# Loads of x issued before the roundings on ScalarE, and two subtractions later on VectorE, in a Strassen feed-forward kernel

## The chip, the cores and the metric

The kernel runs on one core of a Trainium2 chip. A core has five engines with queues of their own: TensorE (PE; its weight loads are shown as PEld), VectorE (DVE), ScalarE (ACT), GpSimd (POOL) and SyncE (SP, which here only issues DMAs). They meet through semaphores. The metric is the time on the device in microseconds, a median of several runs.

## The reference

`x` is 64 x 64 x 1024, float32. Each batch entry picks one of 16 matrices of 64 x 64; its product with x goes through a feed-forward layer of 1024 x 1024 with a bias-free matrix `W_up`, and a rank-8 correction of the expert (one of four) with the highest score is added, then x itself.

```python
W = weights[condition]
y = jnp.einsum('bct,bcd->bdt', x, W)
logits = y_flat @ gate_w.T + expert_bias
one_hot = jax.nn.one_hot(jnp.argmax(logits, axis=-1), E)
base_out = jnp.einsum('bth,oh->bto', y, W_up)
z = jnp.einsum('nh,erh->ner', y_flat, lora_A)
d = jnp.einsum('ner,ehr->neh', z, lora_B) * SCALE
out = x + base_out + jnp.einsum('neh,ne->nh', d, one_hot)
```

## The kernel before

The 64 entries form 16 blocks (`q` = 0 to 15) of two tiles (`t` = 0, 1) of 128 rows by 1024 columns. Even blocks use the slots 0 and 1 of `x_sb`, odd blocks the slots 2 and 3 (`par`). The result is added onto x in `x_sb` itself and stored from there, in halves of 512 columns, so a slot can be loaded for block q+1 only when block q-1 has been stored from it. `stored[t]` counts 16 for each finished store of tile t, 32 for a whole tile.

The big product is a Strassen scheme of two by two quadrants. Its operands of a block are a11, a12, a21, a22 (the turned y of tile 0 and 1, left and right half) and the sums s1 to s4, which GpSimd forms (`add_s1` to `add_s4`). Each operand is split in a high and a low part for the fp32r format: ScalarE rounds it (`round_s1` and so on, all through `round_operand`, line 546), VectorE subtracts the rounded value from the full one (`low_operand`, line 292), and TensorE multiplies three combinations of high and low (`multiply`, 24 or 12 matmuls, line 883). In odd blocks one of the seven products is itself split into seven small ones (`quarter`, 6 matmuls, line 1087), named q1 to q7: their sums are formed on GpSimd (line 505), rounded on ScalarE (`round_quarter`, line 715), their low parts taken on VectorE (`low_quarter`, line 1478) and their results added onto x by `drain` (line 1515).

Blocks 0 and 1 are written out; then come seven pairs of an even and an odd block, of which the first and the last are written out and the five between run in a loop of hardware. The functions `one` (block 1), `even` and `odd` of each engine give the order of its work. The order of each queue is that of the code:

- TensorE, even block: a11, a12, s2, the turn of z of tile 0, s1, a low-rank addition, s3, y of the next block, s4 with the turn of z of tile 1, low-rank additions. Odd block: a11, q2, a12, q1, q5, s2, q3, q6, s1, turn of z, q7, low-rank addition, s3, q4, y of the next block, s4 and so on.
- VectorE, even block: `after_p1` (a score and an eviction), low s2, low s1, score and route of tile 0, low s3, low s4, evictions. Odd block: low q5, `after_p1`, drain q2, low s2, low s1, score, drain q1, low q6, drain q5, low q3, and then what the change moves.
- SyncE stores each half when its last addition is done, and loads the 64 x 64 matrices. In odd blocks it also loads the second tile of the next block itself.
- ScalarE has the roundings, two small moves of z, and loads of x by DMA (`load_x`, lines 534 to 537). A load first waits on ScalarE for `stored[t]` to reach `32 * (q - 1)`, and what stands behind it waits with it.

The route is six small instructions of VectorE (lines 1239 to 1270) that pick the expert and build z; `turn_z` on TensorE waits for it.

Of the kernel before, what the change touches and what calls it, by code (L numbers as in the profile page):

```python
# [5 lines left out]
def adaln_ffn_kernel(  # L6
# [63 lines left out]
    with ctx:  # L70
        def sb(name, shape, dt):
            return ctx.enter_context(nc.sbuf_tensor(name, shape, dt))
# [53 lines left out]
        a21 = sb("a21", [P, BANK], fp32)  # L126
# [92 lines left out]
        def sums(g, n):  # L219
            return 4 * g + SUM_AT[n]  # L220
# [35 lines left out]
        def by_k(ap):  # L256
            return ap.rearrange("q (k n) -> q k n", n=P)
# [32 lines left out]
        def low_operand(eng, op, src, q):  # L290
            eng.wait_ge(high[op], q + 1)
            eng.tensor_tensor(hl[op][:, 1, :, :], by_k(src[:, :]), hl[op][:, 0, :, :].bitcast(fp32), ALU.subtract)\  # L292
               .then_inc(low[op], 1)
# [232 lines left out]
        def _(act):  # L526
# [7 lines left out]
            def load_x(q, par, t):  # L534

                act.wait_ge(stored[t], 32 * (q - 1))
                act.dma_start(x_sb[:, 2 * par + t, :], x_pairs[2 * q + t]).then_inc(x_loaded[2 * par + t], 16)
# [5 lines left out]
            def round_operand(op, src, q, used):  # L543
                if used:
                    act.wait_ge(product_done[op], q)
                act.activation(hl[op][:, 0, :, :], src[:, :].rearrange("q (k n) -> q k n", n=P), ACT.Copy)\  # L546
                   .then_inc(high[op], 1)

            def round_a11(q, used):
                act.wait_ge(y_summed, 4 * q + 1)  # L550
                round_operand("a11", a11, q, used)
# [9 lines left out]
            def round_s1(q, used):  # L561
                act.wait_ge(s1_added, q + 1)
                round_operand("s1", s1_sum, q, used)

            def round_s2(q, used):
                act.wait_ge(s2_added, q + 1)
                round_operand("s2", s2_sum, q, used)

            def round_s4(q, used):
                act.wait_ge(s4_added, q + 1)  # L570
                round_operand("s4", a12, q, used)

            def round_s3(q, used):
                act.wait_ge(s3_added, q + 1)
                round_operand("s3", a21, q, used)
# [44 lines left out]
            def move_z(q, par, t, bank):  # L620
                act.wait_ge(z_turned, 2 * q + t + 1)
                if not (isinstance(q, int) and q == 0):
                    act.wait_ge(delta22 if t else delta12, q)
                act.activation(z_t[t][:, :], bank[:, 0:P], ACT.Copy).then_inc(z_ready, 1)
# [94 lines left out]
                act.activation(fine_weight(n, 0), FINE_SUM[n], ACT.Copy).then_inc(fine_high, 1)  # L719

            def one(q):
                round_s1(q, True)
                round_s2(q, True)
                round_s4(q, True)
                round_s3(q, True)
                load_x(q + 1, 0, 0)
                load_x(q + 1, 0, 1)
                move_z(q, 1, 0, bank_c[:, 0, :])
                round_a11(q + 1, True)
                round_a12(q + 1, True)  # L730
                move_z(q, 1, 1, chains[0][:, 1, :])

            def even(q, g):
                round_s1(q, True)
                round_s2(q, True)
                round_s3(q, True)
                round_s4(q, True)
                load_x(q + 1, 1, 0)
                load_x(q + 1, 1, 1)
                round_even_a22(q, g)  # L740
                if isinstance(g, int) and g == 0:
                    round_fine(5)
                    round_fine(7)
                move_z(q, 0, 0, bank_c[:, 0, :])
                if isinstance(g, int) and g == 0:
                    act.wait_ge(product_done["a22"], 2)
                    act.wait_ge(rebuilt, 4)
                    round_fine(6)
                    round_fine(4)
                round_a11(q + 1, True)  # L750
                round_a12(q + 1, True)
                move_z(q, 0, 1, chains[1][:, 1, :])

            def odd(q, g, closing):
                round_s1(q, True)
                if isinstance(g, int) and g == 0:
                    act.wait_ge(fine_low, 4)
                round_quarter(5, g)
                round_s2(q, True)
                round_quarter(6, g)  # L760
                round_quarter(3, g)
                round_quarter(7, g)
                round_s4(q, True)
                round_s3(q, True)
                round_odd_a22(q, g)
                if not closing:
                    load_x(q + 1, 0, 0)
                move_z(q, 1, 0, y_ps[:, 1, :])
                if not closing:
                    round_a11(q + 1, True)  # L770
                    round_a12(q + 1, True)
                move_z(q, 1, 1, chains[0][:, 1, :])
# [415 lines left out]
        def _(dve):  # L1188
# [119 lines left out]
            def after_p6(q, par):  # L1308
                dve.wait_ge(product_done["s2"], q + 1)
                add_pair(chains[par], par, 0, 1).then_inc(u2_out, 1)  # L1310

            def after_p5(q, par):
                dve.wait_ge(product_done["s1"], q + 1)
                dve.wait_ge(u2_out, q + 1)
                add_bank(bank_b, par, 0, 1).then_inc(p5_out, 1)
# [160 lines left out]
            def low_quarter(n, g):  # L1476
                dve.wait_ge(quarter_high, sums(g, n))
                dve.tensor_tensor(hl_q[n][:, 1, :, :], two(QUARTER_SUM[n]), hl_q[n][:, 0, :, :].bitcast(fp32),
                                  ALU.subtract).then_inc(quarter_low, 1)
# [37 lines left out]
            def odd(q, g, closing):  # L1517
                low_quarter(5, g)
                after_p1(q, 1)
                dve.wait_ge(c21_out, q)  # L1520
                drain(2, g, bank_b, 1, 0, 0)
                low_operand(dve, "s2", s2_sum, q)
                if not closing:
                    low_operand(dve, "s1", s1_sum, q)
                score_p2(q, 1)
                drain(1, g, bank_c, 1, 0, 2)
                low_quarter(6, g)
                drain(5, g, bank_b, 3, 1, 0)
                low_quarter(3, g)
                if closing:  # L1530
                    route(q, 1, 0)
                    low_operand(dve, "s4", a12, q)
                    after_p6(q, 1)
                    drain(3, g, bank_b, 1, 1, 0)
                    drain(6, g, bank_c, 1, 1, 3)
                    low_operand(dve, "s3", a21, q)
                    low_quarter(7, g)
                    low_operand(dve, "s1", s1_sum, q)
                    low_odd_a22(g)
                    after_delta11(q, 1)  # L1540
                    add_columns(q, 0).then_inc(c12_left, 1)
                    after_p7(q, 1)
                    route(q, 1, 1)
                    drain(7, g, bank_c, 3, 1, 5)
                    dve.wait_ge(c12_left, 1)
                    after_p5(q, 1)
                    drain(4, g, bank_c, 3, 0, 0)
                    dve.wait_ge(quarter_out, quarters(g, 4))
                    after_delta21(q, 1)
                    after_delta22(q, 1)  # L1550
                    add_columns(q, 1).then_inc(c12_out, 1)
                    return
                low_quarter(7, g)
                low_operand(dve, "s3", a21, q)
                drain(3, g, bank_b, 1, 1, 0)
                drain(6, g, bank_c, 1, 1, 3)
                route(q, 1, 0)
                after_p6(q, 1)
                low_operand(dve, "s4", a12, q)
                after_p5(q, 1)  # L1560
                drain(7, g, bank_c, 3, 1, 5)
                low_odd_a22(g)
                after_delta11(q, 1)
                score_p7(q, 1)
                route(q, 1, 1)
                drain(4, g, bank_c, 3, 0, 0)
                add_p7(q, 1)
                turn_first_tile(q + 1, chains[0])
                low_operand(dve, "a11", a11, q + 1)
                turn_second_tile(q + 1, a22_even)  # L1570
                low_operand(dve, "a12", a12, q + 1)
                dve.wait_ge(quarter_out, quarters(g, 4))
                after_delta21(q, 1)
                after_delta12(q, 1)
                after_delta22(q, 1)
# [34 lines left out]
```

## Time and profile before

| | us |
|---|---|
| median of 3 runs | 400.69 (400.65 to 401.14) |
| the profiled execution | 400.69 |
| its span | 398.9 |
| TensorE busy | 392.9 (99%) |
| VectorE busy | 314.5 (79%) |
| GpSimd busy | 139.9 (35%) |
| ScalarE busy | 114.7 (29%) |

The span is the time from the first to the last instruction of the program; about 1.8 us of the execution lie around it. An engine's busy time is the union of its instructions; instructions of one engine overlap a little at their ends, so the distance from one start to the next is often shorter than the duration. All times in rows are microseconds from the start of the span.

### The profile page before, as it was taken

Reading aid. Unit: us, or ns where it says so; the run is one execution under the profiler, and the core shown is the slowest. Engines: PE = TensorE matmul, PEld = TensorE weight load, DVE = VectorE, ACT = ScalarE, POOL = GpSimd, SP = SyncE. Lnnn points to the kernel's source line nnn. Section 1 sums busy time; section 2 is a strip of 40 time slices with the busy share of each in tenths; the row PEclk is TensorE's granted clock in tenths of the full one; section 3 lists DMA queues with packets and bytes.
Section 4 is the critical chain, followed back from the end, with each engine's and each line's share of the span. In section 5 each row is a group of like instructions: output and inputs, shape, how many; then the busy total and the mean of one; then the engine's idle time right before and its main releaser. Section 6 shows DMA issues by size and latency. Waiting matters only on the chain.

```text
span 398.9 us, 9766 instructions
## 1 busy us (share of the span) xinstructions
PE 392.9 (99%) x3451; PEld 359.5 (90%) x3451; DVE 314.5 (79%) x719; ACT 114.7 (29%) x226; POOL 139.9 (35%) x121
## 2 busy tenths in 40 slices
PE   7999999999999999999999999999999999999997
PEld 7899998989989899898989899898998989898996
DVE  4899678989886886869878698767868688786885
ACT  5996211433122140223213131131402223030420
POOL 1687202528123170504505072140804135050620
PEclk9999999999999999999999999999999999999999
DMA  7920230411315024231223213150142302223102
GB/s 255 362 59 2 108 118 28 144 76 60 133 42 179 29 76 145 79 138 48 75 94 110 107 56 115 46 191 26 59 158 79 120 33 97 105 93 119 55 31 102
DMA packets 20993, 39.39 MB, mean 99 GB/s; under 512 B 7494, under 2 KB 7750, under 8 KB 20970
## 3 DMA queue, kind: packets, MB, share of 16 engines
q1 hardware_dynamic: 17600, 27.40, 19.0%
q10 hardware_dynamic: 3370, 11.69, 8.6%
q8 instruction: 14, 0.23, 0.3%
q14 instruction: 9, 0.07, 0.1%
HBM read 22.30 MB, written 16.78 MB: 98 GB/s over the span
## 4 chain that ended last, share of the span: by engine, by line
PE 96%; DMA 1%; SPq 1%; ACT 1%; issue 0%; DVE 0%
PE bank_y L883 23%; PE bank_x L883 23%; PE bank_b L883 11%; PE bank_c L934 10%; PE bank_c L1087 5%; PE bank_b L1087 4%; PE y_ps L792 3%; PE bank_x L861 2%; PE bank_x L792 2%; PE bank_y L792 2%; PE bank_c L883 1%; DMA cond_pair<-in_L_cond_weights_dram 1%; PE bank_x L889 1%; PE bank_b L889 1%; PE bank_y L889 1%; PE bank_c L889 1%
## 5 line engine op out<-in xcount | busy, mean ns | idle before, releaser
L546 ACT ACTIVATE hl_a<-a 128x512 fp32r<-128x512 f32 x34 | 21.5, 633 | 105.0 <-DVE a L1414 102.5
L883 PE MATMUL bank_x<-w_a,hl_a 128*128 128x256 f32 (+1 forms) x384 | 51.2, 289 | 0.0
L883 PE MATMUL bank_y<-w_s,hl_s 128*128 128x292 f32 (+1 forms) x384 | 50.9, 288 | 0.0
L883 PEld LDWEIGHTS bank_x<-w_a,hl_a 128*128 128x128 f32 x384 | 49.3, 188 | 0.8 <-issue 0.3
L307 POOL TENSOR_TENSOR s_sum<-a 128x512 f32<-128x512 f32 x9 | 14.0, 1559 | 101.1 <-DVE a L1414 98.0
L883 PEld LDWEIGHTS bank_y<-w_s,hl_s 128*128 128x128 f32 x384 | 49.3, 188 | 0.1
L883 PE MATMUL bank_y<-w_a,hl_a 128*128 128x292 f32 x360 | 47.7, 288 | 0.0
L883 PE MATMUL bank_b<-w_s,hl_s 128*128 128x512 f32 x192 | 47.6, 397 | 0.0
L883 PEld LDWEIGHTS bank_y<-w_a,hl_a 128*128 128x128 f32 x360 | 46.6, 188 | 0.3
L307 POOL TENSOR_TENSOR s_sum<-a,a_even 128x512 f32<-128x512 f32 x7 | 11.5, 1636 | 98.4 <-DVE a_even L1414 98.4
L883 PE MATMUL bank_x<-w_s,hl_s 128*128 128x292 f32 x336 | 44.7, 289 | 0.0
L934 PE MATMUL bank_c<-w_s,hl_s 128*128 128x512 f32 x168 | 44.1, 409 | 0.0
L883 PEld LDWEIGHTS bank_x<-w_s,hl_s 128*128 128x128 f32 x336 | 43.0, 188 | 0.1
L883 PEld LDWEIGHTS bank_b<-w_s,hl_s 128*128 128x128 f32 x192 | 34.9, 188 | 6.7
L934 PEld LDWEIGHTS bank_c<-w_s,hl_s 128*128 128x128 f32 x168 | 29.4, 188 | 11.9 <-issue 5.8
L1288 DVE TENSOR_TENSOR x_sb<-bank_b,x_sb 128x512 f32<-128x512 f32 x32 | 21.8, 682 | 19.2 <-PE bank_b L883 16.4
L292 DVE TENSOR_TENSOR hl_s<-s_sum,hl_s 128x512 fp32r<-128x512 f32 x30 | 35.4, 1217 | 0.8 <-ACT hl_s L546 0.8
L546 ACT ACTIVATE hl_s<-s_sum 128x512 fp32r<-128x512 f32 x32 | 20.2, 633 | 48.1 <-POOL s_sum L307 38.2
L546 ACT ACTIVATE hl_s<-a 128x512 fp32r<-128x512 f32 x32 | 19.5, 628 | 34.1 <-POOL a L315 23.4
L1284 DVE TENSOR_TENSOR x_sb<-bank_y,x_sb 128x512 f32<-128x512 f32 x40 | 27.1, 679 | 1.2 <-PE bank_y L883 1.1
L1284 DVE TENSOR_TENSOR x_sb<-bank_x,x_sb 128x512 f32<-128x512 f32 x40 | 27.0, 676 | 0.3
L320 POOL TENSOR_TENSOR a<-a,s_sum 128x512 f32<-128x512 f32 x16 | 24.1, 1508 | 7.6 <-DVE hl_a L292 7.0
(199 smaller groups left out, 656.0 us busy)
## 6 DMA issues: line engine op xcount, KB each, us to landing
out_dram<-x_sb SPq DMA_DIRECT2D x63, 256.0 KB, 2.0
x_sb<-in_x_dram ACTq DMA_DIRECT2D x22, 512.0 KB, 3.8
x_sb<-in_x_dram SPq DMA_DIRECT2D x10, 512.0 KB, 3.3
w_raw<-in_L_ffn_W_up_dram SPq DMA_DIRECT2D x8, 512.0 KB, 5.8
cond_pair<-in_L_cond_weights_dram SPq DMA_DIRECT2D x64, 16.0 KB, 2.0
out_dram<-x_sb SPq DMA_DIRECT2D x2, 128.0 KB, 1.9
router_sb<-in_L_ffn_lora_A_dram ACTq DMA_DIRECT2D x1, 128.0 KB
lora_b_sb<-in_L_ffn_lora_B_dram SPq DMA_DIRECT2D x1, 128.0 KB, 5.2
```

The lines of the kernel that those rows point to most:

```text
L292: eng.tensor_tensor(hl[op][:, 1, :, :], by_k(src[:, :]), hl[op][:, 0, :, :].bitcast(fp32), ALU.subtract)\
L307: eng.tensor_tensor(s1_sum[:, :], a21[:, :], second[:, :], ALU.add).then_inc(s1_added, 1)
L320: eng.tensor_tensor(a12[:, :], a12[:, :], s2_sum[:, :], ALU.subtract).then_inc(s4_added, 1)
L546: act.activation(hl[op][:, 0, :, :], src[:, :].rearrange("q (k n) -> q k n", n=P), ACT.Copy)\
L792: mm = pe.matmul(bank[j * STRIP:(j + 1) * STRIP, b, d * QUARTER:(d + 1) * QUARTER], cond_pair[rows, 2 * par + t, at:at + STRIP], strips(x_ ...
L861: mm = pe.matmul(dst, hl[op][:, a, k, :], w_of[op][:, b, k, cols], start=(fresh and k == 0 and a + b == 0), stop=(k == KH - 1 and a == 1), ...
L883: mm = pe.matmul(dst, hl[op][:, a, k, :], w[:, b, k, cols], start=(fresh and k == 0 and a + b == 0), stop=(k == KH - 1 and a == 1), skip_g ...
L889: return pe.matmul(dst, z_t[t][:, :], src, start=False, stop=True, skip_group_check=True)
L934: mm = pe.matmul(bank_c[:, 0, :], hl["s4"][:, a, k, :], w_of["s4"][:, b, k, 0:BANK], start=(k == 0 and a + b == 0), stop=(k == KH - 1 and ...
L1087: mm = pe.matmul(bank[:, 0, 0:QUARTER], left[:, a, k, :], right[:, b, k, :], start=(fresh and k == 0 and a + b == 0), stop=(k == 1 and a = ...
L1284: return dve.tensor_tensor(wide(x_part(par, t, half)), bank[:, :, 0:QUARTER], wide(x_part(par, t, half)), ALU.add)
L1288: return dve.tensor_tensor(x_part(par, t, half), bank[:, 0, :], x_part(par, t, half), ALU.add)
```

## The change

On ScalarE, `one` and `even` issue the first load of the next block's x ahead of `round_s1` and the second one behind the second rounding; `odd` issues its load ahead of `round_s1` too. On VectorE, the low part of q7 and that of s3 go, in odd blocks but the last, from ahead of the drains of q3 and q6 to behind `after_p6`, around the low part of s4.

```diff
             def one(q):
+                load_x(q + 1, 0, 0)
                 round_s1(q, True)
                 round_s2(q, True)
+                load_x(q + 1, 0, 1)
                 round_s4(q, True)
                 round_s3(q, True)
-                load_x(q + 1, 0, 0)
-                load_x(q + 1, 0, 1)
...
             def even(q, g):
+                load_x(q + 1, 1, 0)
                 round_s1(q, True)
                 round_s2(q, True)
+                load_x(q + 1, 1, 1)
                 round_s3(q, True)
                 round_s4(q, True)
-                load_x(q + 1, 1, 0)
-                load_x(q + 1, 1, 1)
...
             def odd(q, g, closing):
+                if not closing:
+                    load_x(q + 1, 0, 0)
                 round_s1(q, True)
...
                 round_odd_a22(q, g)
-                if not closing:
-                    load_x(q + 1, 0, 0)
                 move_z(q, 1, 0, y_ps[:, 1, :])
...
-                low_quarter(7, g)
-                low_operand(dve, "s3", a21, q)
                 drain(3, g, bank_b, 1, 1, 0)
                 drain(6, g, bank_c, 1, 1, 3)
                 route(q, 1, 0)
                 after_p6(q, 1)
+                low_quarter(7, g)
                 low_operand(dve, "s4", a12, q)
+                low_operand(dve, "s3", a21, q)
                 after_p5(q, 1)
```

ScalarE's queue in the odd block of the first pair, before. `hl_s` is the split s operand, `hl_q` that of a quarter; the first row here is the last move of z of the even block, and the load stands near the end:

```order
L624 ACTIVATE z_t<-bank_y 128x128
L546 ACTIVATE hl_s<-s_sum 128x512
L715 ACTIVATE hl_q<-q_sum 128x256
L546 ACTIVATE hl_s<-s_sum 128x512
L715 ACTIVATE hl_q<-q_sum 128x256
L715 ACTIVATE hl_q<-a_even 128x256 x2
L546 ACTIVATE hl_s<-a 128x512 x2
L711 ACTIVATE hl_a<-a 128x256
L537 DMA x_sb<-in_x_dram 128x1024
```

The same piece of ScalarE's queue in the changed kernel:

```order
L624 ACTIVATE z_t<-bank_y 128x128
L537 DMA x_sb<-in_x_dram 128x1024
L546 ACTIVATE hl_s<-s_sum 128x512
L715 ACTIVATE hl_q<-q_sum 128x256
L546 ACTIVATE hl_s<-s_sum 128x512
L715 ACTIVATE hl_q<-q_sum 128x256
L715 ACTIVATE hl_q<-a_even 128x256 x2
L546 ACTIVATE hl_s<-a 128x512 x2
L711 ACTIVATE hl_a<-a 128x256
```

The load, with its wait, has moved ahead of the nine roundings of the block.

VectorE's queue in the odd block of the first pair, before, from the low part of quarter 3 on (`a_even` holds the sums of quarters 3 and 7; the rows L1239 to L1270 are the route, L1284 is `after_p6`):

```order
L1478 TENSOR_TENSOR hl_q<-a_even,hl_q 128x256 x2
L292 TENSOR_TENSOR hl_s<-a,hl_s 128x512
L1515 TENSOR_TENSOR x_sb<-bank_b,x_sb 128x256
L1515 TENSOR_TENSOR x_sb<-bank_c,x_sb 128x256
L1239 TENSOR_REDUCE best<-bank_x 128x1
L1243 SCALAR_TENSOR_TENSOR ranks<-bank_x,best,rank_w 128x4
L1249 TENSOR_REDUCE first<-ranks 128x1
L1253 SCALAR_TENSOR_TENSOR bank_x<-ranks,first,bank_x 128x32
L1266 CAST z_parts<-bank_x 128x2x32
L1270 TENSOR_TENSOR z_parts<-bank_x,z_parts 128x2x32
L1284 TENSOR_TENSOR x_sb<-bank_y,x_sb 128x512
L292 TENSOR_TENSOR hl_s<-a,hl_s 128x512
```

and in the changed kernel:

```order
L1478 TENSOR_TENSOR hl_q<-a_even,hl_q 128x256
L1515 TENSOR_TENSOR x_sb<-bank_b,x_sb 128x256
L1515 TENSOR_TENSOR x_sb<-bank_c,x_sb 128x256
L1239 TENSOR_REDUCE best<-bank_x 128x1
L1243 SCALAR_TENSOR_TENSOR ranks<-bank_x,best,rank_w 128x4
L1249 TENSOR_REDUCE first<-ranks 128x1
L1253 SCALAR_TENSOR_TENSOR bank_x<-ranks,first,bank_x 128x32
L1266 CAST z_parts<-bank_x 128x2x32
L1270 TENSOR_TENSOR z_parts<-bank_x,z_parts 128x2x32
L1284 TENSOR_TENSOR x_sb<-bank_y,x_sb 128x512
L1478 TENSOR_TENSOR hl_q<-a_even,hl_q 128x256
L292 TENSOR_TENSOR hl_s<-a,hl_s 128x512 x2
```

Of the three low parts that stood ahead of the drain of quarter 3, only quarter 3's own is left there; that of quarter 7 now stands behind `after_p6`, and that of s3 behind that of s4.

## Rows read from the trace of the kernel before

**Rows 1.** The page: engine totals, and TensorE's granted clock in 40 slices.
```profile
PE 392.9 (99%) x3451; PEld 359.5 (90%) x3451; DVE 314.5 (79%) x719; ACT 114.7 (29%) x226; POOL 139.9 (35%) x121
...
PEclk9999999999999999999999999999999999999999
```

**Rows 2.** ScalarE in order of time (start, us, instruction, idle before), 171 and 187 us.
```profile
170.75 0.55 ACTq L537 DMA_DIRECT2D x_sb<-in_x_dram  x1
171.50 0.63 ACT L707 ACTIVATE hl_a<-a_even 128x512 fp32r<-128x512 f32 x1 [0.46 <-issue]
...
187.36 0.42 ACT L715 ACTIVATE hl_q<-q_sum 128x256 fp32r<-128x256 f32 x1
```

**Rows 3.** SyncE's stores of tile 0 in order of time, and from issue to landing.
```profile
165.61 0.34 SPq L367 DMA_DIRECT2D out_dram<-x_sb  x1
...
187.44 0.33 SPq L367 DMA_DIRECT2D out_dram<-x_sb  x1
...
DMA to landing us min/median/max: 2.0/2.0/2.0
```

**Rows 4.** GpSimd in order of time, even and odd block.
```profile
166.86 1.29 POOL L320 TENSOR_TENSOR a<-a,s_sum 128x512 f32<-128x512 f32 x1
168.12 1.74 POOL L315 TENSOR_TENSOR a<-a 128x512 f32<-128x512 f32 x1
...
188.53 0.92 POOL L505 TENSOR_TENSOR q_sum<-q_sum,a_even 128x256 f32<-128x256 f32 x1
189.53 0.74 POOL L505 TENSOR_TENSOR a_even<-a_even,q_sum 128x256 f32<-128x256 f32 x1
```

**Rows 5.** VectorE in order of time, low parts of s2 and s1, even block.
```profile
167.90 0.81 DVE L292 TENSOR_TENSOR hl_s<-s_sum,hl_s 128x512 fp32r<-128x512 f32 x1
...
168.63 1.77 DVE L292 TENSOR_TENSOR hl_s<-s_sum,hl_s 128x512 fp32r<-128x512 f32 x1
```

**Rows 6.** VectorE in order of time, odd block.
```profile
187.81 1.05 DVE L1478 TENSOR_TENSOR hl_q<-q_sum,hl_q 128x256 fp32r<-128x256 f32 x1 [0.54 <-ACT hl_q L715]
...
189.48 0.41 DVE L1515 TENSOR_TENSOR x_sb<-bank_b,x_sb 128x256 f32<-128x256 f32 x1
...
189.81 1.01 DVE L292 TENSOR_TENSOR hl_s<-s_sum,hl_s 128x512 fp32r<-128x512 f32 x1
...
199.93 0.68 DVE L292 TENSOR_TENSOR hl_s<-a,hl_s 128x512 fp32r<-128x512 f32 x1
```

**Rows 7.** TensorE in order of time, even and odd block.
```profile
170.01 3.19 PE L883 MATMUL bank_x<-w_s,hl_s 128*128 128x292 f32 x24
173.03 0.27 PE L898 MATMUL bank_c<-ident,z_parts 128*128 128x128 f32 x1
...
192.30 0.88 PE L1087 MATMUL bank_b<-w_q,hl_q 128*128 128x256 f32 x6
193.02 3.18 PE L883 MATMUL bank_y<-w_s,hl_s 128*128 128x292 f32 x24
...
200.30 0.96 PE L1087 MATMUL bank_c<-w_q,hl_q 128*128 128x256 f32 x6
...
201.33 3.19 PE L883 MATMUL bank_y<-w_s,hl_s 128*128 128x292 f32 x24
```

**Rows 8.** In order of time, first pair: SyncE's stores, TensorE, VectorE.
```profile
72.07 1.32 SPq L367 DMA_DIRECT2D out_dram<-x_sb  x3
...
75.51 3.25 PE L883 MATMUL bank_x<-w_s,hl_s 128*128 128x292 f32 x24
78.77 0.30 PE L898 MATMUL bank_c<-ident,z_parts 128*128 128x128 f32 x1
...
101.52 0.41 DVE L1478 TENSOR_TENSOR hl_q<-a_even,hl_q 128x256 fp32r<-128x256 f32 x1
...
102.05 0.30 PEld L1087 LDWEIGHTS bank_b<-w_a,hl_q 128*128 128x128 f32 x2 [0.28 <-issue]
...
102.08 0.36 PE L1087 MATMUL bank_b<-w_a,hl_q 128*128 128x256 f32 x1
```

## The prediction, made before the changed kernel ran

> **What bounds the kernel now.** I read the engine totals first. TensorE is busy for 392.9 of 398.9 us, at the full granted clock in every slice [rows 1], so there is nothing to win but some 6 us, most of them at the two ends. A change of order on other engines can only do harm or little: it does harm if it hands TensorE an operand later than TensorE is ready for it. So the reading is one of slack, block by block. Between 120 and 354 us two blocks (an even and an odd one) repeat every 46.8 us; I take the pair from 163.9 to 210.7 us for all steady pairs. The run that was profiled took 400.69 us, which is also the median, and its span is 398.9 us; the 1.8 us around the span are kept.
>
> **Part 1: the loads of x on ScalarE.** The change removes no load and adds none: of the 22 loads on ScalarE, 14 (one in block 1, in each of 7 even and in each of 6 odd blocks) now stand ahead of the rounding of s1, and 8 between the second and the third rounding of block 1 and of the even blocks. GpSimd's and SyncE's queues keep their order. A load is two things: a wait until the tile of the block before has been stored, and an issue. Before, it stood behind all the roundings, when the store had long landed. Now it stands ahead of `round_s1`, and everything behind it on ScalarE waits with it: the rounding of s1 and s2, in odd blocks also those of all quarter sums. VectorE waits for these roundings, TensorE for VectorE.
>
> When does the store land? In the even block the second half of tile 0 of the block before is issued at 165.61 and lands 2.0 us later, at 167.6; in the odd block it is issued at 187.44 and lands at 189.45 [rows 3]. What ScalarE needs after that: its issue of a load and the next rounding after it stand 0.75 us apart in the even block now (170.75 to 171.50) [rows 2]; without the second wait, about 0.7 us from landing to the first rounding. I take 0.7, with 0.5 and 1.0 as its ends.
>
> *Even block, steady (6 of them).* round_s1 starts at 165.61 + 2.0 + 0.7 = 168.3. The next rounding follows 0.6 later, takes 0.63 (the row at 171.50) [rows 2], and ends at 169.55. The low part of s2 on VectorE was begun at 167.90 and will begin at 169.6. Would it be held by GpSimd? The row for this: the low part of s1 took 1.77 us, from 168.63 to 170.40, and its end lies 0.54 behind the end of the GpSimd instruction that ran from 168.12 to 169.86 [rows 4, 5]. That GpSimd instruction took 1.74, the one before it 1.29; the first lost its time to VectorE. With VectorE idle both take 1.29, so GpSimd is done at 169.4 and the low part of s2 takes the undisturbed 0.68 [rows 6], to 170.28. From such an end to the product that waits for it pass 0.15 us (low part of quarter 3 101.52 + 0.41 = 101.93, its product 102.08) [rows 8]. So the s2 product begins at 170.43, where it began at 170.01 [rows 7]: 0.42 us lost, six times, 2.5 us. Behind it the low part of s1 ends at 170.9 instead of 170.40 [rows 5], 0.5 late, and with it the route of VectorE; TensorE's turn of z at 173.03 [rows 7], which waits for the route, is itself 0.42 late: under 0.1 at the worst, and I take nothing. The second load of the even block waits for two more stores; three leave within 1.32 us (the row of the first pair [rows 8]), so the last lands near 169.0, while GpSimd forms s3 only by 169.4: nothing.
>
> *Even block of the first pair.* There VectorE was later, and so is the store: issued at 72.07 [rows 8]. 72.07 + 2.0 + 0.7 = 74.8 for s1, 76.0 for the end of s2's rounding, 76.75 for its low part, 76.9 for the product, which began at 75.51 [rows 8]: 1.4 us. It gives 0.24 back: the turn of z came at 78.77, 3.26 after the product's start, while the same product steadily takes 3.02 (170.01 to 173.03) [rows 7, 8]; that wait is gone when the product itself is late. 1.15 us.
>
> *Odd block (6 with a load).* round_s1 starts at 187.44 + 2.0 + 0.7 = 190.15, the rounding of quarter sum 5 at 190.75, where it was 187.36 [rows 2]; it ends at 191.15. VectorE's queue stands with the low part of quarter 5 at its head: 191.2 where it was 187.81 [rows 6]. GpSimd meanwhile: quarter 6 from 188.53 without its wait for VectorE, 0.74 each for three quarters (0.92 with the wait) [rows 4] to 190.75, then s4 1.29 to 192.0. The low part that arrives at 191.2 waits for that and ends 0.3 after, at 192.3. From the end of this low part to the end of the eviction `drain(2)` passed 189.89 - 188.86 = 1.03 [rows 6]: now 193.3. Quarter 5 on TensorE may start 0.15 later, 193.45, and takes 0.72 (192.30 to 193.02) [rows 7], so s2 not before 194.17. By the other way: GpSimd's s3 starts when VectorE lets go at 192.3, ends 1.15 later at 193.45, the low part of s2 ends 0.55 after that at 194.0, the product starts at 194.15. Both say 194.17 against 193.02 [rows 7]: 1.15 us. Without any hold by GpSimd it would be 191.6, 192.65, 193.3 and 193.45, a loss of 0.4. After s2 VectorE is free of GpSimd and catches up: low s1 (0.68), the score (0.2), two evictions and the low parts of 6 and 3 (four times 0.41) [rows 6, 8] end by 196.5; quarter 3 on TensorE is due at 194.17 + 3.02 = 197.2.
>
> The store's landing and the hold by GpSimd each have a rule, and neither is used in the sum. The Trainium skill, DMA: Bandwidth & Descriptors, section "Anatomy of one DMA", fits a transfer issued by GpSimd as 2.0 us plus its bytes over 436 GB/s, which is 2.6 us for 256 KB where the row here has 2.0 for a store that SyncE issues; by the page each of the 13 waits would be 0.6 longer and the result near 421 us; the row decides. On the hold by GpSimd the Trainium skill, SBUF — State Buffer, section "Who interferes with whom", says that the later of the two engines is blocked fully, not slowed; a low part that runs at half speed beside GpSimd would give about 1.05 in place of 1.15 us per odd block, 0.6 us in all; that the 1.77 us row ends 0.54 behind GpSimd's agrees with the page.
>
> **Part 2: two low parts on VectorE in odd blocks.** The low part of quarter 7 and that of s3 move behind the evictions of quarters 3 and 6, the route and the eviction `after_p6`. The evictions ahead of which they stood wait for TensorE's quarters 3 and 6 anyway, so the route does not start earlier for their going. Now the low part of 7 takes the place of the 199.93 row [rows 6]: 199.93 to 200.34 (0.41 [rows 8]), plus 0.15, 200.49; TensorE begins this quarter at 200.30 [rows 7]. 0.17 us lost, if I leave 0.02 off for reading errors. Then 0.33 and 0.6 on, the low part of s3 runs 200.87 to 201.55 and its product may start at 201.70; it was 201.33 [rows 7], now 201.50 by the first loss. 0.19 more. Together 0.36 us in each of six blocks; what follows (after_p5, drain 7, the odd low part, after_delta11) starts at 201.5 and holds three instructions of 0.68 and two of 0.41, so it ends by 204.4, and the next thing VectorE waits for is the end of the s3 product, 201.70 + 3.02 = 204.72: just covered. No hold by GpSimd there: it is done by then. From below this part could cost nothing, if product 7 hid its wait, and gains nothing, since nothing starts earlier by it; from above 0.7, each of the two waits at twice its size.
>
> **The sum.** Six odd blocks: 1.15 + 0.36 = 1.51, 9.0 us, less 0.25 once, since in the first pair quarter 3 already waits (its weights come at 102.05 after 0.28 idle [rows 8]) and VectorE's delay there is covered: 8.8. Even blocks 2.5 + 1.15 = 3.65. Block 1: its loads wait for stores of block 0 at a point where the s1 low part comes much later, nothing. Together 12.4 us, 413.1 us. The low end: odd 0.4 + 0.2, even 0.2, first 0.9, gives 3.6 + 1.2 + 0.9 = 5.7, 406.4; it needs every guess on its good side at once, and the range stops at 408.5, where about half of the holds fall away. The high end: the hand-back takes 1.0 in place of 0.7 in 13 blocks, 3.9 more, 417.
>
> **Rivals.** (a) The wait at the loads is hidden and only part 2 costs: 6 x 0.36 = 2.2, 402.9 us. It would need the low parts of s2 to have more room than their delay. In the odd block this low part ended at 189.81 + 1.01 = 190.82 [rows 6], 2.05 before the last moment (193.02 - 0.15), and the roundings come 3.4 later; in the even block at 167.90 + 0.81 = 168.71 [rows 5], 1.15 before it, for a delay of 1.7. 5%. (b) The waits add up: the store's landing slips because loads and stores now meet, by 0.6 us or more per block, 13 x 0.6 = 7.8, 421 us. For it speaks that stores of tile 1 and loads of tile 0 are now under way together; against it, that the load comes only after the very store that is waited for, whose 2.0 us [rows 3] it can't touch. 8%. The time by the page on DMA, named above, would be this one. (c) The other side: no new wait at all, and the small waits of the first pair (0.24 and 0.25) go, 400.2 us. It decides at the landing: it would have to be at 164.8 at the latest to leave round_s1 in its place, before the store is even issued at 165.61. 2% for it, and 2% for a time within 0.2%. (d) Milder holds, between (a) and the forecast, 404 to 408.5: 3%. The forecast, 408.5 to 417, holds 80%. A difference of 0.2% (0.8 us) is about what the measurement can tell from none. Slower by more than that: 96%; within that 2%, faster 2%.
>
> **What would show it.** In the changed profile the rounding of s1 stands 2 to 3 us later in even blocks and over 3 us in odd ones, directly behind a load; the s2 product begins 0.4 us after the end of a12 in even blocks; in odd blocks quarter 5 and s2 together begin 1.15 us late, and TensorE waits for VectorE at quarter 7 and at s3 by 0.2 us each; the pair takes 46.8 + 1.9 = 48.7 us instead of 46.8; the clock stays at its full level, as in every slice now [rows 1]. The forecast is wrong if the first rounding comes under 0.5 us after the landing, if GpSimd is done before low quarter 5 arrives, or if the pair's period is under 48 us.

## The result and the profile after

The changed kernel takes 413.72 us (413.23 to 413.93, 4 runs) where the kernel before takes 400.87 (400.65 to 401.14, 4 runs): a ratio of 1.032, 95% interval 1.030 to 1.034. The profiled execution of the changed kernel took 414.89 us with a span of 413.1, 1.2 us above the median; what most of that 1.2 may be is told below.

The page of the changed kernel, engine totals, granted clock and the chain that ended last:

```profile
PE 397.9 (96%) x3451; PEld 360.7 (87%) x3451; DVE 296.9 (72%) x719; ACT 109.6 (27%) x226; POOL 130.8 (32%) x121
...
PEclk9999999999999999999999999999999999999999
...
PE 66%; DVE 15%; issue 7%; DMA 7%; ACT 2%; ACTq 1%; SPq 1%; DVEq 0%
```

TensorE does the same 3451 matmuls at the same clock [rows 1]. VectorE and GpSimd are even less busy than before, by 17.6 and 9.1 us, though nothing was taken from them: what vanished is time in which one held the other. The chain tells the rest: it runs through DMA, ScalarE and VectorE, where TensorE was 96% of it before. The same line on the page of the kernel before:

```profile
PE 96%; DMA 1%; SPq 1%; ACT 1%; issue 0%; DVE 0%
```

Who waited for whom, TensorE of the changed kernel:

```profile
PE bank_b L1087 <- DVE x_sb L1515: 5.8, 6, 1.0
PE bank_x L883 <- DVE hl_s L292: 2.8, 4, 1.2
```

Six waits for an eviction (L1515, `drain` of quarter 2) are the six odd blocks: five of 1.0 us, and 0.6 in the first pair. Four waits for the low part of s2 are in even blocks: two of 1.2 us (first pair, first of the loop) and two of 0.2. Shorter waits are not in this view; they show in the distance between starts.

The block lengths. TensorE in order of time, the first products (a11) of an even block, of the odd one and of the next even one, in the kernel before:

```profile
163.87 3.28 PE L883 MATMUL bank_x<-w_a,hl_a 128*128 128x292 f32 x24
...
184.83 3.18 PE L883 MATMUL bank_y<-w_a,hl_a 128*128 128x292 f32 x24
```

and in the changed kernel:

```profile
169.34 3.28 PE L883 MATMUL bank_x<-w_a,hl_a 128*128 128x292 f32 x24
...
190.57 3.18 PE L883 MATMUL bank_y<-w_a,hl_a 128*128 128x292 f32 x24
...
218.20 0.99 PE L883 MATMUL bank_x<-w_a,hl_a 128*128 128x292 f32 x6
```

The even block is 20.96 long before and 21.23 after, the odd one 25.90 (the next a11 of before starts at 210.73) and 27.63. Over the whole profiled execution:

| blocks | before, us each | after, us each | difference, all |
|---|---|---|---|
| start to the a11 of block 1 | 45.77 | 46.11 | 0.3 |
| block 1 | 23.59 | 23.58 | 0.0 |
| even, first pair | 21.25 | 22.30 | 1.05 |
| even, first of the loop | 20.86 | 22.29 | 1.43 |
| even, other 5 | 20.85 to 20.96 | 21.21 to 21.32 | 1.9 |
| odd, first pair | 26.44 | 27.34 | 0.9 |
| odd, other 5 | 25.90 to 25.96 | 27.62 to 27.72 | 8.6 |
| last odd block to the end | 26.85 | 26.87 | 0.0 |

The sum is 14.2, the difference of the two spans. One row stands out: the first even block of the loop lost 1.43 where its five sisters lost 0.4. In it the store that the load waits for landed late (the view of the store's line, in the changed kernel):

```profile
L367 SPq DMA_DIRECT2D out_dram<-x_sb x1: 332/332/332, 121.0 to 121.0; - x1
...
  ACT hl_s L546: 6.3, 1
...
DMA to landing us min/median/max: 3.1/3.1/3.1
```

3.1 us in place of 2.0, and the view names who waited: the rounding of s1. The block's loss is larger by about the same microsecond, which would be most of the profiled execution's 1.2 us above the median; the landings of the other executions are not on record. A store's landing time was of no account before; now its scatter goes into the kernel's time.

The DMA queues from 121.0 to 122.6 show a transfer of 16 KB beside this store, on a queue of its own, which began at 121.64:

```profile
q8 instruction: 1, 0.02, 3.4%
```

Other late stores have one too: in the changed kernel those issued at 111.62 (landed after 4.1 us, such a transfer at 112.57) and at 134.39 (3.5 us, at 135.40), and in the kernel before one issued at 130.67 (4.3 us, at 131.67). ScalarE waited for none of these three. But one store, issued at 48.15 in block 1, landed after 4.6 us without it. That this traffic delays a landing is therefore a likely reading and not shown; that such landings also occur in the kernel before is.

**The even block.** ScalarE in order of time, changed kernel:

```profile
173.22 0.34 ACTq L537 DMA_DIRECT2D x_sb<-in_x_dram  x1
173.66 1.16 ACT L546 ACTIVATE hl_s<-s_sum 128x512 fp32r<-128x512 f32 x2 [5.32 <-DMA out_dram<-x_sb]
174.48 0.34 ACTq L537 DMA_DIRECT2D x_sb<-in_x_dram  x1
174.92 1.15 ACT L546 ACTIVATE hl_s<-a 128x512 fp32r<-128x512 f32 x2
```

The two roundings of `s_sum` are s1 and s2, and the profile itself says that ScalarE idled 5.32 us for a DMA out of `x_sb`. The store is issued at 171.03 and lands at 173.0; the load goes out at 173.22, the first rounding 0.63 after the landing. VectorE, GpSimd and TensorE of the same block:

```profile
174.85 1.29 DVE L292 TENSOR_TENSOR hl_s<-s_sum,hl_s 128x512 fp32r<-128x512 f32 x2 [1.40 <-ACT hl_s L546]
```

```profile
172.28 1.30 POOL L320 TENSOR_TENSOR a<-a,s_sum 128x512 f32<-128x512 f32 x1
173.53 1.31 POOL L315 TENSOR_TENSOR a<-a 128x512 f32<-128x512 f32 x1
```

```profile
172.46 3.18 PE L883 MATMUL bank_y<-w_a,hl_a 128*128 128x292 f32 x24
175.69 3.26 PE L883 MATMUL bank_x<-w_s,hl_s 128*128 128x292 f32 x24
178.78 0.27 PE L898 MATMUL bank_c<-ident,z_parts 128*128 128x128 f32 x1
```

GpSimd's second instruction takes 1.31 where it took 1.74 [rows 4], and the two low parts together 1.29, so nothing is held. The s2 product starts 3.23 after a12 in place of 3.02, and lasts 3.09 to the next start in place of 3.02.

Where those 0.07 lie can be read from the first instructions of the product. Weight loads (PEld) and matmuls of s2, kernel before:

```profile
169.89 0.31 PEld L883 LDWEIGHTS bank_x<-w_s,hl_s 128*128 128x128 f32 x2
170.01 0.42 PE L883 MATMUL bank_x<-w_s,hl_s 128*128 128x292 f32 x2
```

and changed kernel:

```profile
175.66 0.19 PEld L883 LDWEIGHTS bank_x<-w_s,hl_s 128*128 128x128 f32 x1 [0.24 <-issue]
175.69 0.37 PE L883 MATMUL bank_x<-w_s,hl_s 128*128 128x292 f32 x1
175.90 0.41 PE L883 MATMUL bank_x<-w_s,hl_s 128*128 128x256 f32 x2
```

Before, the first weight load began 0.12 ahead of its matmul, under the last matmul of a12. Now it begins only 0.03 ahead, and from the first matmul to the second pass 0.21 us in place of 0.13. From the second matmul on the distances are the old ones.

**The odd block.** ScalarE, VectorE, GpSimd and TensorE in order of time, changed kernel:

```profile
195.38 0.35 ACTq L537 DMA_DIRECT2D x_sb<-in_x_dram  x1
195.83 0.63 ACT L546 ACTIVATE hl_s<-s_sum 128x512 fp32r<-128x512 f32 x1 [6.17 <-DMA out_dram<-x_sb]
196.37 0.40 ACT L715 ACTIVATE hl_q<-q_sum 128x256 fp32r<-128x256 f32 x1
```

```profile
196.81 1.26 DVE L1478 TENSOR_TENSOR hl_q<-q_sum,hl_q 128x256 fp32r<-128x256 f32 x1 [3.78 <-ACT hl_q L715]
...
198.70 0.41 DVE L1515 TENSOR_TENSOR x_sb<-bank_b,x_sb 128x256 f32<-128x256 f32 x1
199.03 1.32 DVE L292 TENSOR_TENSOR hl_s<-s_sum,hl_s 128x512 fp32r<-128x512 f32 x2
```

```profile
196.49 1.30 POOL L320 TENSOR_TENSOR a<-a,s_sum 128x512 f32<-128x512 f32 x1
197.74 1.46 POOL L315 TENSOR_TENSOR a<-a 128x512 f32<-128x512 f32 x1
```

```profile
199.24 0.97 PE L1087 MATMUL bank_b<-w_q,hl_q 128*128 128x256 f32 x6 [1.03 <-DVE x_sb L1515]
200.05 3.19 PE L883 MATMUL bank_y<-w_s,hl_s 128*128 128x292 f32 x24
...
204.51 2.99 PE L883 MATMUL bank_b<-w_s,hl_s 128*128 128x512 f32 x12
207.34 0.27 PE L898 MATMUL y_ps<-ident,z_parts 128*128 128x128 f32 x1
207.44 0.98 PE L1087 MATMUL bank_c<-w_q,hl_q 128*128 128x256 f32 x6
...
208.74 3.25 PE L883 MATMUL bank_y<-w_s,hl_s 128*128 128x292 f32 x24
```

The low part of quarter 5 reaches VectorE at 196.81, 0.32 after GpSimd has begun s4, and ends at 198.07, 0.28 after GpSimd's 197.79. The eviction of quarter 2 stands behind it and ends at 199.11; quarter 5 starts at 199.24. From a11 on, s2 starts 9.48 in place of 8.19 after it: 1.29 us. Quarter 7 starts 2.93 after s1 in place of 2.83, s3 1.30 after quarter 7 in place of 1.03.

### The profile page after: what moved, and what is told of

It is laid out like the page before. It is cut to its first block, busy times and chain, and to the rows that moved or that the text cites. A ratio compares the mean times of both kernels' runs of the same rounds, so it can differ in the third digit from the quotient of the medians.

```text
span 413.1 us, 9756 instructions
## 1 busy us (share of the span) xinstructions
PE 397.9 (96%) x3451; PEld 360.7 (87%) x3451; DVE 296.9 (72%) x719; ACT 109.6 (27%) x226; POOL 130.8 (32%) x121
## 3 DMA queue, kind: packets, MB, share of 16 engines
HBM read 22.30 MB, written 16.78 MB: 95 GB/s over the span
## 4 chain that ended last, share of the span: by engine, by line
PE 66%; DVE 15%; issue 7%; DMA 7%; ACT 2%; ACTq 1%; SPq 1%; DVEq 0%
PE bank_y L883 16%; PE bank_x L883 15%; PE bank_b L883 11%; DVE a L1414 5%; DMA out_dram<-x_sb 5%; PE bank_c L1087 4%; PE bank_b L1087 3%; PE bank_c L934 3%; DVE x_sb L1288 3%; DVE x_sb L1284 2%; PE bank_x L861 2%; PE y_ps L792 2%; PE bank_y L792 1%; DMA cond_pair<-in_L_cond_weights_dram 1%; PE bank_c L883 1%
## 5 line engine op out<-in xcount | busy, mean ns | idle before, releaser
L546 ACT ACTIVATE hl_s<-s_sum 128x512 fp32r<-128x512 f32 x32 | 19.3, 628 | 81.3 <-DMA out_dram<-x_sb 77.8
L292 DVE TENSOR_TENSOR hl_s<-s_sum,hl_s 128x512 fp32r<-128x512 f32 x30 | 22.1, 774 | 12.3 <-ACT hl_s L546 12.3
L1284 DVE TENSOR_TENSOR x_sb<-bank_y,x_sb 128x512 f32<-128x512 f32 x40 | 27.2, 679 | 1.2 <-PE bank_y L883 1.1
L1284 DVE TENSOR_TENSOR x_sb<-bank_x,x_sb 128x512 f32<-128x512 f32 x40 | 27.1, 678 | 0.6
L1478 DVE TENSOR_TENSOR hl_q<-q_sum,hl_q 128x256 fp32r<-128x256 f32 x14 | 12.2, 869 | 20.9 <-ACT hl_q L715 20.9
L320 POOL TENSOR_TENSOR a<-a,s_sum 128x512 f32<-128x512 f32 x16 | 21.6, 1352 | 7.5 <-DVE hl_a L292 7.0
```

The lines of the kernel that those rows point to most:

```text
L320: eng.tensor_tensor(a12[:, :], a12[:, :], s2_sum[:, :], ALU.subtract).then_inc(s4_added, 1)
L1284: return dve.tensor_tensor(wide(x_part(par, t, half)), bank[:, :, 0:QUARTER], wide(x_part(par, t, half)), ALU.add)
```

## The experiments

Where a difference is under 1 us I go by the block lengths of the profiled executions as well as by the times: the stretch before block 1 took between 45.8 and 47.5 us in them, and that scatter is in every time. It lies in the loading of the first inputs: where the stretch was long, TensorE waited there once for 1.3 us for a rounding of the weights (run of only VectorE's part) or for 1.5 us for a DMA of x (run of only the load of the odd blocks), waits that the kernel before doesn't show.

**Only VectorE's part.** The loads stand as before.

```diff
-                low_quarter(7, g)
-                low_operand(dve, "s3", a21, q)
                 drain(3, g, bank_b, 1, 1, 0)
...
                 after_p6(q, 1)
+                low_quarter(7, g)
                 low_operand(dve, "s4", a12, q)
+                low_operand(dve, "s3", a21, q)
```

> Only the move of the two low parts on VectorE; the loads stand where they stood before. Theory (each term stands by itself): TensorE waits 0.17 us at quarter 7 and 0.19 us at s3 in six odd blocks, 2.2 us in all, 403.1 us against 400.9 of before. Rival 1 (the low parts only matter once the loads are late): no change, 400.9. Rival 2 (they carry most of the loss): over 407.

Measured 404.03 us against 401.06, ratio 1.006 (1.005 to 1.008). The steady odd block is 26.34 to 26.40 long in place of 25.9: 0.44 us, against the 0.36 expected; even blocks are unchanged. The blocks hold 2.4 us of the 3.0 between the medians (5 times 0.44, and 0.23 in the first pair); the start of this profile is 1.5 us longer than before, so the rest can well be scatter. So VectorE's part costs by itself, also where the roundings are early.

**Only the loads.** The whole change on ScalarE, VectorE as before.

> Only the move of the loads on ScalarE; VectorE's order is that of before. Theory: 13 waits for a store's landing ahead of the rounding of s1 cost about 1.2 us in each of six odd blocks and 0.3 to 1.1 in seven even ones; with the 2.2 us of VectorE's part taken off the changed kernel's 413.7, 411.5 us. Rival (the two parts overlap, since late roundings find VectorE's low parts moved or not moved): the time of the changed kernel, 413.7, or the loads alone cost less than 9 us.

Measured 410.97 us, ratio 1.024 (1.023 to 1.026): 9.9 us. The even blocks are those of the changed kernel (22.27 in the first pair, then 21.18 to 21.31), the odd ones 27.17 to 27.28, 0.44 less than there. The two parts add up: 9.9 and 3.0 are the 12.85 of the change.

**Only the load of the odd blocks.**

```diff
             def odd(q, g, closing):
+                if not closing:
+                    load_x(q + 1, 0, 0)
                 round_s1(q, True)
...
                 round_odd_a22(q, g)
-                if not closing:
-                    load_x(q + 1, 0, 0)
```

> Of the whole change only the load of the odd blocks goes ahead of the rounding of s1. Theory: 5 steady odd blocks at 1.3 us and about 0.5 in the first pair, 7.0 us, 407.9 us; no even block is longer than before. Rival (even and odd blocks share the loss, a late x tile or a late store in one delays the other): well under 407, and even blocks longer as well.

Measured 408.84 us (407.31 to 409.44), ratio 1.018 (1.016 to 1.020), 7.8 us where 7.0 was expected. The blocks hold 7.1 of them; the start of this profile is 1.6 us longer than before. Even blocks keep their 20.85 to 20.95; the odd ones are 27.19 to 27.29, so 1.3 each, and 26.96 in the first pair, 0.5. The same six waits for the eviction L1515 are there, 5.7 us in all.

**Only the loads of the even blocks.**

```diff
             def even(q, g):
+                load_x(q + 1, 1, 0)
                 round_s1(q, True)
                 round_s2(q, True)
+                load_x(q + 1, 1, 1)
                 round_s3(q, True)
                 round_s4(q, True)
-                load_x(q + 1, 1, 0)
-                load_x(q + 1, 1, 1)
```

> Of the whole change only the loads of the even blocks (both) move, block 1 and the odd blocks as before. Theory: 1.1 us in the first pair and 0.3 to 0.4 in six more even blocks, about 3.4 us, 404.3 us. Together with the run of the odd load alone this should give the loads' sum of 10 to 11 us. Rival (the waits add up in full, 2.8 us of delay in each of seven even blocks): 420.

Measured 404.08 us, ratio 1.007 (1.005 to 1.008), 3.0 us. 1.0 us is in the even block of the first pair (22.26), the others are 21.21 to 21.31 and one 20.88. The steady odd blocks are at most 0.11 longer (25.92 to 26.03); the odd block of the first pair is 0.2 longer (26.67), though nothing moved in it. Of that, 0.18 us is an idle stretch of TensorE ahead of quarter 4 for which the profile names no cause, and which stands in the run of only the low part of s3 as well. The two kinds of load make up that of all loads by block lengths (7.1 and 3.3 against 10.1 us), and less closely by the medians (7.8 and 3.0 against 9.9), which hold the scatter of the start.

**The loads earlier, but behind what is urgent.** Here they stand behind the rounding of s2 in even blocks and behind that of quarter 7 in odd ones.

```diff
             def even(q, g):
                 round_s1(q, True)
                 round_s2(q, True)
+                load_x(q + 1, 1, 0)
+                load_x(q + 1, 1, 1)
                 round_s3(q, True)
                 round_s4(q, True)
-                load_x(q + 1, 1, 0)
-                load_x(q + 1, 1, 1)
...
                 round_quarter(7, g)
+                if not closing:
+                    load_x(q + 1, 0, 0)
                 round_s4(q, True)
                 round_s3(q, True)
                 round_odd_a22(q, g)
-                if not closing:
-                    load_x(q + 1, 0, 0)
```

> The kernel before with the loads issued earlier, but behind the roundings that are urgent: both loads of an even block behind the rounding of s2, that of an odd block behind the rounding of quarter 7. Theory (the wait ahead of an urgent rounding is the cost, not the early transfer): the stores have landed by the time ScalarE gets there or nothing urgent waits, so the time is that of before, 400.9, within 0.4 us. Rival (the earlier transfers meet the stores and slow them or the weights' loads): slower by 0.3 us or more per block, 404 us or more.

Measured 401.0 us (12 runs) against 401.24 (29 runs), ratio 0.9997 (0.998 to 1.001). ScalarE of this kernel, even block and odd block:

```profile
168.15 1.60 ACTq L537 DMA_DIRECT2D x_sb<-in_x_dram  x2
170.26 1.16 ACT L546 ACTIVATE hl_s<-a 128x512 fp32r<-128x512 f32 x2 [2.44 <-POOL a L315]
...
191.82 0.42 ACT L715 ACTIVATE hl_q<-a_even 128x256 fp32r<-128x256 f32 x1 [0.73 <-POOL a_even L505]
192.14 0.34 ACTq L537 DMA_DIRECT2D x_sb<-in_x_dram  x1
193.51 0.64 ACT L546 ACTIVATE hl_s<-a 128x512 fp32r<-128x512 f32 x1 [1.28 <-POOL a L320]
```

In the even block the first load leaves 3.9 us after the block's a11, as in the changed kernel, again directly behind a landing; but ScalarE waits 2.44 us for GpSimd there anyway. In the odd block the load leaves 3.1 us earlier than it did (192.14, against 194.93 in the trace of the kernel before, where the block began 0.3 earlier), in a stretch where ScalarE waits 1.28 us for GpSimd; that is still 2.2 later than in the changed kernel. So an earlier transfer neither helps nor harms, in even blocks at the very time of the changed kernel and in odd ones up to 3.1 us early; the wait in front of an urgent rounding is what costs.

**The evictions ahead of the held low part.** The changed kernel with this order at the head of VectorE's odd block.

```diff
-                low_quarter(5, g)
                 after_p1(q, 1)
                 dve.wait_ge(c21_out, q)
                 drain(2, g, bank_b, 1, 0, 0)
+                low_quarter(5, g)
```

> The changed kernel with VectorE's first work of an odd block in another order: the score, the eviction of a11's product and that of quarter 2 ahead of the low part of quarter 5. Theory (two paths of nearly the same length end at s2: the low part of quarter 5 with the evictions behind it, and GpSimd's s3 with the low part of s2 behind it): quarter 5 starts about 1 us sooner, but the product of s2 only 0.15 us, 6 times, 412.8 us against 413.7. Rival (the eviction behind the held low part alone sets the start of s2): 1.0 us less in six blocks, 407.7 us.

Measured 413.93 us, ratio 1.032 (1.029 to 1.034): no gain that can be told, where I expected 0.9 us. TensorE and GpSimd of this kernel:

```profile
197.17 0.97 PE L1087 MATMUL bank_b<-w_q,hl_q 128*128 128x256 f32 x6
198.96 3.25 PE L883 MATMUL bank_y<-w_s,hl_s 128*128 128x292 f32 x24 [0.81 <-DVE hl_s L292]
202.05 0.88 PE L1087 MATMUL bank_b<-w_a,hl_q 128*128 128x256 f32 x6
```

```profile
196.80 1.46 POOL L315 TENSOR_TENSOR a<-a 128x512 f32<-128x512 f32 x1
```

Its a11 starts at 189.62, so quarter 5 comes 7.55 after it in place of 8.67, a microsecond sooner, and s2 9.34 after it in place of 9.48: the 0.14 is there. But s2 now waits itself and lasts 3.09 in place of 3.02, and the block is 27.57 long against 27.62. The rival, an eviction that alone sets the start, is out: the second path, GpSimd's s3 until 198.26 and the low part 0.55 after it, ends at nearly the same time.

**GpSimd out of the way.** The changed kernel with one wait on GpSimd, so that s4 and s3 begin behind VectorE's low parts.

```diff
                 quarter(7, columns(a22_even, 0), columns(a22, 0), ALU.subtract)
+                pool.wait_ge(quarter_low, sums(g, 3))
                 add_s4(pool, q)
```

> The changed kernel, but GpSimd begins s4 of an odd block only when VectorE has the low part of quarter 3, so that neither s4 nor s3 lies beside the late low parts of quarter 5 and s2. Theory (the odd block's loss at s2 is partly GpSimd holding VectorE): the low part of quarter 5 takes 0.41 in place of 1.26 us, quarter 5 and s2 start 0.85 to 0.9 us sooner in five blocks and 0.5 in one, 4.9 us less, 408.8 us. Rival (the late rounding alone sets the loss, the hold lies beside it): 413.7. Rival 2 (GpSimd's late s4 and s3 become the bound themselves): over 414.

Measured 410.2 us (409.24 to 410.74), ratio 1.021 (1.019 to 1.023), 3.5 us less than the changed kernel where 4.9 was expected. By the block lengths the odd blocks give back 4.3 us; the start of this profile is 1.0 us longer than that of the changed kernel's. VectorE of this kernel, and TensorE's quarter 5:

```profile
195.72 0.42 DVE L1479 TENSOR_TENSOR hl_q<-q_sum,hl_q 128x256 fp32r<-128x256 f32 x1 [3.78 <-ACT hl_q L716]
```

```profile
197.31 0.99 PE L1088 MATMUL bank_b<-w_q,hl_q 128*128 128x256 f32 x6 [0.16 <-DVE x_sb L1516]
198.13 3.19 PE L884 MATMUL bank_y<-w_s,hl_s 128*128 128x292 f32 x24
```

The same low part, come at the same point of its block, takes 0.42 in place of 1.26. The steady odd block is 26.75 to 26.91 long, 0.8 less; the first pair's only 0.16 less, where I had expected 0.5. Of the 1.29 us lost at s2, 0.86 are gone. What is left, 198.13 - 189.51 - 8.19 = 0.43, is the late rounding without the hold.

**The control.** The same wait on GpSimd in the kernel with only VectorE's part moved.

> The control of the run above: the same wait on GpSimd in the kernel with only VectorE's two low parts moved and the loads where they were before (404.0 us there). Theory: there the roundings come early, quarter 5 and s2 have room for the hold, and s4 and s3 are wanted only behind after_p6, so 404.0 within 0.5 us. Rival (the wait on GpSimd shortens the odd block by itself): 400 us or less.

Measured 404.74 us (402.89 to 406.39), ratio 1.008 (1.005 to 1.011); steady odd blocks 26.34 to 26.43, as without the wait. The median lies 0.7 us above the 404.0 that was expected within 0.5, and the stretch before block 1 was the longest of all profiles, 47.5. In the steady blocks, where the roundings are early, GpSimd's hold of VectorE costs nothing.

**VectorE's part in two.** Only the low part of quarter 7 late, with that of s3 left ahead of the drains:

> The kernel before with only the low part of quarter 7 moved behind after_p6; that of s3 stays early. Theory: quarter 7 waits 0.17 us in six odd blocks; behind it the low part of s4 ends later, which nobody waits for yet: 1.0 us, 401.9 us. Rival (the small wait is hidden by the turn of z ahead of it): 400.9.

Measured 401.92 us against 401.24, ratio 1.002 (1.001 to 1.004), 12 runs; the steady odd blocks are 26.03 to 26.23, 0.1 to 0.3 longer. And only the low part of s3 late:

> The kernel before with only the low part of s3 moved, to behind that of s4; that of quarter 7 stays early. Theory: low s4 from 199.93, low s3 from 200.53 to 201.21, so its product could start at 201.36 where it started at 201.33: nothing, 400.9 to 401.1 us. The loss at s3 in the changed kernel then comes from the two moves together. Rival (a low part that ends so late costs by itself, as weights have to be loaded after it): 0.2 us in six blocks, 402.1 us.

Measured 401.72 us, ratio 1.002 (1.000 to 1.004), 12 runs; steady odd blocks 26.00 to 26.12, 0.1 to 0.2 longer, where nothing was expected; the rival that was named, a cost of the late end itself, is what came, at half its size. TensorE of this last kernel shows why:

```profile
201.63 0.40 PE L889 MATMUL bank_x<-lora_b_hl,z_t 128*128 128x256 f32 x2
201.91 3.25 PE L883 MATMUL bank_y<-w_s,hl_s 128*128 128x292 f32 x24
205.00 0.88 PE L1087 MATMUL bank_c<-w_a,hl_a 128*128 128x256 f32 x6
```

The start is only 0.04 late (0.28 after the pair ahead of it, in place of 0.24), but the product lasts 3.09 to the next start in place of 3.03, again between its first and second matmul (0.21 us in place of 0.13). Each move alone costs 0.1 to 0.3 us a block, both together 0.44.

## Why the prediction was right, and where its terms were off

The forecast was 413.1, the measurement 413.72; the loss is 12.85 us where 12.4 was worked out. The steady pair takes 48.9 us where 48.7 was forecast. By its steps:

- *The wait at the load.* As forecast: the rounding of s1 stands behind the landing of the store, directly behind a load. The landing is 2.0 us after the issue, and the hand-back from landing to first rounding 0.63 where 0.7 was taken. The Trainium skill, DMA: Bandwidth & Descriptors, section "Anatomy of one DMA", fits a transfer that GpSimd issues as 2.0 us plus its bytes over 436 GB/s. An estimate by it, 2.6 us for 256 KB, would have given 421 us. These stores are issued by SyncE, and in both kinds of steady block they landed after 2.0 us, but for the one at 120.98.
- *Even blocks.* 0.42 forecast, 0.3 to 0.45 measured; the start of s2 lost only 0.21 (the hand-back and the distance between two roundings, 0.54, were shorter than taken), and 0.07 came from the late weight load, which the forecast did not have. In the first pair 1.15 forecast, 1.05 measured (1.0 in the run of the even loads alone).
- *Odd blocks, s2.* 1.15 forecast, 1.29 measured. Both paths to s2 were as described: the low part of quarter 5 comes just after GpSimd has begun s4, is held to its end, and the eviction behind it sets the start of quarter 5, 8.67 after a11 where 8.62 was worked out. The rest, 0.09, is quarter 5 itself, which lasts 0.81 after its wait in place of 0.72. That the hold is the larger part is shown by the run without it: 0.86 of the 1.29 us go.
- *VectorE's part.* 0.17 and 0.19 forecast; 0.10 at quarter 7, 0.27 at s3 and 0.06 in the length of the s3 product measured, 0.44 in all against 0.36.
- *The first pair's odd block.* 1.26 forecast, 0.90 measured. This term was the one most off. I had taken the steady block's sum less the old wait at quarter 3; here s2 lost less (quarter 5 waits 0.63 us, not 1.03). Why was not taken apart; the run without the hold gives this block back only 0.16 us.
- *Block 1.* Nothing forecast, nothing measured (23.59 and 23.58), though ScalarE idled there for a store as well: that wait is covered.

One term was missing: the first weight load of a product that has waited does not run ahead under the matmul before it. It adds 0.06 to 0.09 us per wait, some 1.4 us over 13 blocks (0.15 in an odd one, 0.07 in an even one). The total came out close because the first pair and the shorter hand-back offset part of it. The rivals are out by number: the wait is not hidden (9.9 us for the loads alone), it does not add up in full (even blocks lose 0.3 to 0.4 of a 2.7 us delay), and the loads' earlier traffic costs nothing by itself. The slip of a landing on which rival (b) rested did come, in one of the 13 waits (the store issued at 120.98), and cost about a microsecond there.

Two things stay open: whether the transfer on the queue `q8 instruction` is what made the landing late, and why the odd block of the first pair lost less than the others.

## What to carry to other kernels

A DMA issue on a compute engine carries its wait with it, and the wait stops everything behind it on that queue. Put it where the condition has long been met, or where the engine waits for something else anyway; earlier is not better when nobody needs the data earlier. When an engine is late, ask also whom it will now meet: about half of the odd block's loss came not from the late rounding itself but from the subtraction behind it arriving just after GpSimd had begun.

## What the runs showed of the hardware

- A float32 subtraction with both operands in SBUF on VectorE ran 0.42 us for 256 columns alone, and 1.26 us when a GpSimd instruction had begun 0.32 us before it; it ended 0.28 after GpSimd's end. So it was held until the other was nearly done, not slowed by a share. The Trainium skill, SBUF — State Buffer, section "Who interferes with whom", says that the port pair which the two engines share is an exclusive lock, and that a VectorE instruction with two SBUF inputs contends with a GpSimd instruction that reads SBUF. The trace agrees, but for 0.14 us: behind GpSimd's end only 0.28 of the 0.42 were left.
- A product of 24 matmuls whose operand came late lasted 3.09 us from its start to the next one's, in place of 3.02; one of six matmuls 0.81 in place of 0.72. The difference lies between the first and the second matmul (0.21 us in place of 0.12 to 0.13), where the first weight load began with its matmul and not ahead of it. The product a11 of the even block, whose first weight load begins only 0.01 ahead of its matmul in the kernel before, lasts 3.12 us there (163.87 to 166.99). I had not expected this.
- A store of 256 KB from SBUF, issued by SyncE, landed after 2.0 to 2.3 us in most steady blocks, after 3.1 us in one of the changed kernel and after 4.3 us once in the kernel before.
